# Expert slots that look up and gather their token rows instead of having them scattered, and a reordered first stage

## The chip, the cores and the metric

The kernel runs on the eight cores of one Trainium2 chip. The time is device microseconds of the slowest core; a profile shows one execution on one core in detail. Cores 0 to 3 compute for the first image and 4 to 7 for the second. Every core computes all of layer 0 for its image, and a quarter of the rows of layer 1.

## The reference, cut to what matters

```python
x = x + _L0_conv_ref(_ln_c(x), ...)                  # attention over 48 x 48 positions
t = _to_tokens(x)
t = t + _L0_ffn_ref(_ln_t(t), ...)                   # experts: below
... layer 1 in the same manner ...

def _L0_ffn_ref(x, Wr, br, ln_g, ln_b, W1, b1, W2, b2):
    probs = softmax(xt @ Wr + br)                    # 8 experts, 2304 tokens of 256 channels an image
    top_p, top_idx = top_k(probs, 2)
    weights = top_p / top_p.sum(-1)
    xe = xn * ln_g[e] + ln_b[e]
    y = gelu(xe @ W1[e] + b1[e]) @ W2[e] + b2[e]     # hidden size 1024
    out = sum over the two chosen experts of weights * y
```

## The kernel before, in words

The program is a chain of stages. Each is a block in which the five engines have programs of their own, synchronised by semaphores. At a block's end all engines meet. The order inside an engine's program is written out by hand, so a wait holds everything behind it on that engine. SP issues plain DMAs in its program's order; GpSimd issues the indirect ones. All of GpSimd's DMAs go through one queue (q0 in the profile), all of SP's through another (q1).

**First stage** (`first_project`). Six chunks of 384 tokens. Per chunk: GpSimd adds the two channel halves (`add_channels`), TensorE sums them (`mean`), VectorE subtracts (`centre`), ScalarE squares, TensorE sums (`variance`), ScalarE takes the root, VectorE inverts, TensorE spreads, VectorE scales (`normalise`). Then the result is split in two 16-bit parts: ScalarE makes the high one (`norm_high`), GpSimd the low one (`norm_low`). `queries_keys` on TensorE needs both. GpSimd and ScalarE also split six weights in the same manner. GpSimd's last six instructions fill rows 96 to 127 of three query buffers, a small tile and two key buffers of 32 x 9216.

**Attention** (`softmax_attention`) has 18 units. At units 2 to 11 SP also issues ten transfers of zeros to `x_sorted` in HBM, a table of 25 x 256 slots of 1048 bytes.

**Routing** picks two experts for each token. **The sort** (`dispatch`): a token goes to two slots. The slots of an expert are consecutive, in tiles of 256; 25 tiles suffice for any routing. TensorE counts each token's rank in its expert (`rank_ps`) and turns the tokens from channel-major to rows (`x_ps`, L1841); ScalarE copies the rows out (L1856); VectorE computes the slots (L1877 to L1893), the weight rows of each tile (`w_row`, L1894 to L1899) and the tiles' first bias (`tile_bias`, L1900 to L1908). Each row has six 32-bit notes ahead of its 256 channels (two 16-bit parts each): its two slots, where its outputs go, and its two weights. GpSimd scatters each of the 18 row tiles twice (L1917), loads the weights of tiles 0 and 1 between (L1922), waits until all scatters have landed, and ends.

**The tile loop** (`sorted_experts`): for each of 25 tiles SP loads 256 rows (four buffers), TensorE turns them back (`turn`, L2008), VectorE casts, TensorE multiplies by W1 (48 products of 256 columns), ScalarE applies gelu and splits, TensorE multiplies by W2 (48 more). VectorE finds in the row's notes which slot it stands in (`take_note`, five small operations), scales the output (L2091), and GpSimd scatters it to `y_rows` (L1982). GpSimd also loads the weights three tiles ahead (L1970), 2.1 MB a tile, once the tile that used the buffer has its products. TensorE's order is: turn of tile j+1, hidden products of j, output products of j-1.

**Adding back** (`add_tokens`): SP fetches the two outputs of each token, chunk by chunk (L2307). TensorE first turns the routing weights of all six chunks (`w_ps`, two buffers), ScalarE copying each out (`turned_weights`, L2352). Then per chunk VectorE adds the two outputs (`combine`, L2359), TensorE turns the sum and adds the bias product (`t_ps`, L2342 and L2344), and VectorE adds it to `x_cm` (L2364).

## Time and profile before

| | |
|---|---|
| median of three timed runs | 1500.87 us (1495.5 to 1504.99) |
| the profiled execution's own time | 1495.6 us |
| its span on the slowest core, core 7 | 1493.8 us |
| spans of the eight cores | 1479.1 to 1493.8 us |
| TensorE busy | 1267.0 us (85%) |
| VectorE busy | 914.1 us (61%) |
| ScalarE busy | 831.6 us (56%) |
| GpSimd busy | 797.1 us (53%) |
| sort, from core 7's trace | 738.6 to 798.7 us |
| tile loop | 798.7 to 1083.6 us |
| adding back | 1093.9 to 1117.6 us |

The span runs from the first to the last instruction of a core; the time stands a little above it. Busy shares are averages over stages that are bound by different things, so what a change is worth must be read in its stage. The instructions that issue DMAs from SP are not counted as busy; GpSimd's indirect ones show the time in which their descriptors are written, and the data move later. The granted clock of TensorE has two levels here, 2.4 GHz (1.00) and 1.2 GHz (0.50).

### The profile page before, as it was taken

The page shows a single profiled execution, that of the slowest core. Times are in us where ns is not written, and L with a number is a line of the kernel's source. Part 1 is how long each engine was busy: PE and PEld are TensorE (multiplying, and loading weights), DVE is VectorE, ACT ScalarE, POOL GpSimd, SP SyncE. Part 2 cuts the span into 40 slices and gives each one's busy share as a digit, 9 for nine tenths or more (in the row PEclk, how much of TensorE's full clock was granted, in tenths as well). Part 3 has the DMA queues.
Part 4 walks back from the last instruction along what each step waited for, and adds up shares of the span by engine and source line. Part 5 has one row for each costly group of instructions (what it writes and reads, how often), then busy time and mean ns, then how long its engine had stood idle before and what let it go on. Part 6 is the DMA issues. An engine that isn't in the chain of part 4 may idle for free. (4 is left out here: it accounts for less than half of the span.)

```text
span 1493.8 us, 50252 instructions; the slowest of 8 cores (1479.1 to 1493.8 us)
## 1 busy us (share of the span) xinstructions
PE 1267.0 (85%) x22115; PEld 998.2 (67%) x22115; DVE 914.1 (61%) x1691; ACT 831.6 (56%) x1332; POOL 797.1 (53%) x566
## 2 busy tenths in 40 slices
PE   6958999899999999996814999999948569998687
PEld 4614687878876776763503898989845368886566
DVE  3557878777777877813612555555436746666467
ACT  3404868788688888971413556565515545554134
POOL 3343578888677987973271232222213479950154
PEclk9957999999999999998756999999967889999779
DMA  5660134232423233211555677777333941121030
GB/s 150 188 147 2 44 93 137 86 90 87 141 93 109 87 96 102 64 38 37 195 162 169 213 238 255 227 253 230 142 136 101 222 107 46 46 50 41 0 100 31
...
## 3 DMA queue, kind: packets, MB, share of 16 engines
...
## 5 line engine op out<-in xcount | busy, mean ns | idle before, releaser
L1289 DVE TENSOR_REDUCE part_max<-m_ps 128x1 f32<-128x512 f32 (+1 forms) x720 | 418.1, 632 | 129.2 <-PE m_ps L1117 127.2
L1262 ACT ACTIVATE prob<-s_ps 128x1024 f32<-128x1024 f32 x324 | 330.7, 1025 | 106.1 <-PE s_ps L1135 104.7
L1365 POOL TENSOR_TENSOR prob<-prob 128x1024 f32<-128x1024 f32 x108 | 256.6, 2381 | 143.7 <-ACT prob L1262 117.2
L1117 PE MATMUL m_ps<-ks,qs 96*32 96x512 f16 (+1 forms) x2880 | 282.6, 374 | 18.0 <-PEq L98 11.5
L1135 PE MATMUL s_ps<-qs,ks 128*32 128x256 f16 x5184 | 232.7, 276 | 21.2 <-ACT prob L1262 9.5
L1147 PE MATMUL acc_ps<-prob,vs 128*32 128x256 f32 x2592 | 229.4, 384 | 2.1 <-issue 1.7
L1135 PEld LDWEIGHTS s_ps<-qs,ks 128*32 128x32 f16 x5184 | 177.2, 98 | 66.3 <-ACT prob L1262 15.2
L1495 PE MATMUL s_ps<-qs,ks 124*32 124x192 f16 x3520 | 135.7, 248 | 26.3 <-PEq L98 19.6
L2055 ACT ACTIVATE h<-h_ps,tile_bias 128x256 f32<-128x256 f32 x200 | 92.0, 460 | 107.2 <-PE h_ps L139 107.1
L1117 PEld LDWEIGHTS m_ps<-ks,qs 96*32 96x32 f16 x2880 | 111.5, 98 | 57.1 <-DVE part_max L1289 24.4
L1573 DVE TENSOR_SCALAR kept<-s_ps 128x768 f32<-128x768 f32 x110 | 105.2, 957 | 70.3 <-PE s_ps L1495 70.3
L1552 ACT ACTIVATE kept<-s_ps 128x768 f32<-128x768 f32 x110 | 89.3, 812 | 92.8 <-PE s_ps L1495 92.8
L1508 PE MATMUL acc_ps<-kept,vs 128*32 128x192 f32 x1760 | 133.5, 327 | 6.4 <-issue 5.4
L1495 PEld LDWEIGHTS s_ps<-qs,ks 124*32 124x32 f16 x3520 | 112.1, 96 | 38.2 <-issue 29.5
L1147 PEld LDWEIGHTS acc_ps<-prob,vs 128*32 128x32 f32 x2592 | 107.8, 110 | 43.8 <-ACT taken_sb L1200 6.3
L2103 DVE TENSOR_TENSOR hl<-h,hh 128x256 f16<-128x256 f32 x200 | 85.0, 425 | 73.2 <-ACT hh L2060 73.2
L1970 POOL DMA_INDIRECT w<-w_scratch,w_row x23 | 22.5, 979 | 183.9 <-PE y_ps L2035 183.4
L137 PE MATMUL h_ps<-x,w 128*128 128x256 f16 x400 | 110.2, 276 | 0.6 <-ACT h L2055 0.6
L138 PE MATMUL h_ps<-x,w 128*128 128x256 f16 x400 | 110.2, 275 | 0.0
L139 PE MATMUL h_ps<-x,w 128*128 128x256 f16 x400 | 110.1, 275 | 0.0
L2033 PE MATMUL y_ps<-w,hh 128*128 128x256 f16 x400 | 109.0, 273 | 0.0
L2034 PE MATMUL y_ps<-w,hh 128*128 128x256 f16 x400 | 109.0, 273 | 0.0
...
## 6 DMA issues: line engine op xcount, KB each, us to landing
...
x_sorted<-zero SPq DMA_DIRECT2D x10, 655.0 KB, 11.3
...
v_scratch<-v_tok SPq DMA_DIRECT2D x12, 384.0 KB, 4.5
picked<-y_rows SPq DMA_DIRECT2D x12, 384.0 KB, 7.9
...
```

The source lines that it names most:

```text
L137: pe.matmul(out, w_hi, x_hi, start=first, stop=False)
L138: pe.matmul(out, w_hi, x_lo, start=False, stop=False)
L139: return pe.matmul(out, w_lo, x_hi, start=False, stop=last)
L1117: mm = pe.matmul(m_ps[quarter * HD:(quarter + 1) * HD, n % BANKS, 0:size], qs[unit % Q_RING][0:3 * HD, h, first:first + HD], ks[unit // Q_ ...
L1135: mm = pe.matmul(s_ps[i % 2][quarter * HD:(quarter + 1) * HD, h], ks[unit // Q_UNITS][:, h, first:first + HD], qs[unit % Q_RING][:, h], st ...
L1147: mm = pe.matmul(acc_ps[h * HD:(h + 1) * HD, 0:QB], vs[unit // Q_UNITS][:, kt, h * HD:(h + 1) * HD], prob[:, i % PROBS, h], start=kt == 0, ...
L1262: act.activation(prob[:, i % PROBS], s_ps[i % 2][:], ACT.Exp, scale=SCALE).then_inc(weighed, 1)
L1289: dve.tensor_reduce(part_max[:, b, h * Q_TILES + tile, run:run + 1], m_ps[:, n % BANKS, 0:KEY_RUNS[run][1]], AX.X, ALU.max).then_inc(item_ ...
L1365: pool.tensor_tensor(prob2[:, pair % 2], prob[:, i % PROBS], prob[:, (i + 1) % PROBS], ALU.add).then_inc(paired, 1)
L1495: mm = pe.matmul(out.rearrange("p (b t) -> p b t", b=OWN_ROWS // BAND), ks[:, g * QUAD + h, key:key + CELL], queries_of(qs[:, g * QUAD + h ...
L1508: mm = pe.matmul(acc_ps[h * HD:(h + 1) * HD, p % 2, 0:QUERIES], vs[:, row * CELLS + col, g * P + h * HD:g * P + (h + 1) * HD], kept[:, n % ...
L2033: pe.matmul(out, hh[:, b, m, tok], w2(j % W_RING, 0, m), start=m == 0, stop=False)
```

## The change

The table `x_sorted`, its clearing, the scatters into it and the notes go. `dispatch` stores each token once, as a plain row of 1024 bytes, in `x_rows` (SP, six stores). VectorE writes each slot as 128 times a high part plus a low part, and makes two one-hot tables, the high one multiplied by the token's row number plus one. TensorE multiplies and sums them, so that for each slot the number of its token comes out (`row_ps`); the numbers above 1920 go by a sum of their own. From it VectorE makes `source` (row to gather) and `target` (row of `y_rows`) for all slots at once. GpSimd gathers tile rows by `source`: tiles 0 and 1 in `dispatch`, the rest in the loop, from the same queue as weights and scatters. `w_row` is made ahead of the slots, and tile 0's weights are loaded first. There is no wait for landing at `dispatch`'s end. In the loop the outputs are copied unscaled; `add_tokens` weighs them, the second on ScalarE, the first on VectorE while adding. In the first stage chunk 1 moves behind chunk 0's normalisation on three engines, the first low part moves from GpSimd to VectorE, and each fill follows a chunk's other work on GpSimd. The four row buffers, the rows and the one-hot tables lie in the memory of `raw`.

```diff
+ROW_RING = 4
+RUN_TILES = (NCH - 1) * SUB
+RUN_ROWS = RUN_TILES * P
+SLOT_TILES = TILES * HALVES
+ROUND_TO_P = 1.5 * 2.0 ** 23 * P
...
             mean(0)
-            mean(1)
             variance(0)
             spread(0)
+            mean(1)
...
             squares(0)
             deviation(0)
-            squares(1)
             weight_high(0)
             norm_high(0)
+            squares(1)
             weight_high(1)
...
+            def norm_low(c):
+                dve.wait_ge(x_high, c + 1)
+                dve.tensor_tensor(xl[:, :, chunk[c]], centred[:, :, chunk[c]], xh[:, :, chunk[c]], ALU.subtract).then_inc(x_low, 1)
...
             centre(0)
             add_squares(0)
-            centre(1)
             invert(0)
             normalise(0)
+            norm_low(0)
+            centre(1)
             add_squares(1)
...
             weight_low(0)
-            norm_low(0)
             weight_low(1)
             add_channels(2)
...
-            pool.wait_ge(x_low, NCH)
-            pool.wait_ge(w_low, len(weights))
-            for n, (operand, value) in enumerate(rows):
-
-                pool.wait_ge(rows_set, n)
+                operand, value = rows[c]
+                pool.wait_ge(both_ready, min(c + 4, NCH))
+                pool.wait_ge(x_low, min(c + 2, NCH))
+                pool.wait_ge(w_low, min(c + 2, len(weights)))
                 pool.memset(operand, value).then_inc(rows_set, 1)
+                pool.wait_ge(rows_set, c + 1)
...
-                    sp.wait_ge(zero_set, 1)
-                    sp.dma_start(cleared[v - 2], zero[:].unsqueeze(1).broadcast_to(list(cleared.shape[1:]))).then_inc(zeros_stored, 16)
...
+        @block.sync
+        def _(sp):
+            for c in range(NCH):
+                sp.wait_ge(rows_ready, (c + 1) * SUB)
+                sp.dma_start(rows_of(x_rows, c), token_rows[:, c * SUB:(c + 1) * SUB]).then_inc(rows_stored, 16)
...
+                pe.wait_ge(low_made, s + 1)
+                pe.wait_ge(number_made, s + 1)
+                for t in range(TT):
+                    run = t // RUN_TILES
+                    mm = pe.matmul(row_ps[:, run, s], lows[:, s, t], numbered[:, s, t],
+                                   start=t % RUN_TILES == 0, stop=t in (RUN_TILES - 1, TT - 1))
+            mm.then_inc(numbers_summed, 1)
...
-                dve.tensor_reduce(notes[:, :, 4 + s], weighing[:, s], AX.X, ALU.add).then_inc(noted, 1)
+                dve.tensor_reduce(token_w[:, s], weighing[:, s], AX.X, ALU.add).then_inc(weighted, 1)
...
                                    first[:].unsqueeze(1).broadcast_to([P, TILES, E]), ALU.is_ge))
             then(dve.tensor_reduce(owner[:], begun[:], AX.X, ALU.add))
             then(dve.scalar_tensor_tensor(out=row32[:], in0=owner[:], scalar=float(P), in1=own_row.broadcast_to([P, TILES]),
                                           op0=ALU.mult, op1=ALU.add))
             dve.tensor_copy(w_row[:], row32[:]).then_inc(w_row_ready, 1)
+            then(dve.scalar_tensor_tensor(out=place[:], in0=first[:].unsqueeze(1).broadcast_to([P, TT, E]), scalar=float(SLOTS),
...
+                                          in1=rank_ps[:, 0:TT * E].rearrange("p (t e) -> p t e", e=E), op0=ALU.mult, op1=ALU.add))
+            for s in range(2):
+                then(dve.tensor_tensor(picked[:], place[:], hots[s][:], ALU.mult))
+                then(dve.tensor_reduce(slot[:, s], picked[:], AX.X, ALU.add))
+            then(dve.tensor_scalar(slot_high[:], slot[:], 0.25 - P / 2, None, ALU.add))
+            then(dve.tensor_scalar(slot_high[:], slot_high[:], ROUND_TO_P, None, ALU.add))
+            then(dve.tensor_scalar(slot_high[:], slot_high[:], -ROUND_TO_P, None, ALU.add))
+            then(dve.tensor_tensor(slot_low[:], slot[:], slot_high[:], ALU.subtract))
+            dve.wait_ge(numbers_set, 3)
+            for s in range(2):
+                dve.tensor_tensor(highs[:, s], high_number[:].unsqueeze(1).broadcast_to([P, TT, SLOT_TILES]),
+                                  slot_high[:, s].unsqueeze(2).broadcast_to([P, TT, SLOT_TILES]), ALU.is_equal).then_inc(high_made, 1)
+                dve.tensor_tensor(lows[:, s], low_number[:].unsqueeze(1).broadcast_to([P, TT, P]),
+                                  slot_low[:, s].unsqueeze(2).broadcast_to([P, TT, P]), ALU.is_equal).then_inc(low_made, 1)
+                dve.wait_ge(high_made, s + 1)
+                dve.tensor_tensor(numbered[:, s], highs[:, s], row_number.unsqueeze(2).broadcast_to([P, TT, SLOT_TILES]),
+                                  ALU.mult).then_inc(number_made, 1)
+            dve.wait_ge(numbers_summed, 1)
+            then(dve.tensor_scalar(beyond[:], row_ps[:, 1], 0.0, float(RUN_ROWS), ALU.is_gt, ALU.mult))
+            then(dve.tensor_tensor(beyond[:], beyond[:], row_ps[:, 1], ALU.add))
+            then(dve.tensor_tensor(row1[:], beyond[:], row_ps[:, 0], ALU.add))
+            then(dve.tensor_tensor(row[:], row1[:, 0], row1[:, 1], ALU.add))
+            then(dve.tensor_scalar(spare[:], row[:], -1.0, 0.0, ALU.add, ALU.max))
+            dve.tensor_copy(source[:].rearrange("p j h -> p (j h)"), spare[:]).then_inc(source_ready, 1)
+            dve.wait_ge(source_ready, 1)
+
+            then(dve.tensor_scalar(second[:], row1[:, 1], 0.0, float(N), ALU.is_gt, ALU.mult))
+            then(dve.scalar_tensor_tensor(out=second[:], in0=row[:], scalar=-1.0, in1=second[:], op0=ALU.add, op1=ALU.add))
+            then(dve.tensor_scalar(spare[:], row[:], 0.0, None, ALU.is_equal))
+            then(dve.tensor_tensor(spare[:], spare[:], spare_row[:], ALU.mult))
+            then(dve.tensor_tensor(second[:], second[:], spare[:], ALU.add))
+            then(dve.tensor_copy(target[:].rearrange("p j h -> p (j h)"), second[:]))
             then(dve.tensor_tensor(begun[:], owner[:].unsqueeze(2).broadcast_to([P, TILES, E]),
                                    expert_number.unsqueeze(1).broadcast_to([P, TILES, E]), ALU.is_equal))
...
-            for t in range(TT):
-                pool.wait_ge(rows_ready, t + 1)
-                for s in range(2):
-                    pool.indirect_dma_start(x_sorted, bass.IndirectOffsetOnAxis(ap=slot[:, s, t:t + 1], axis=0),
-                                            rows[:, t], None).then_inc(scattered, 16)
-                if t in W_TILES:
-                    j = W_TILES.index(t)
-                    pool.wait_ge(w_row_ready, 1)
-                    pool.indirect_dma_start(w[:, j], None, w_dram, bass.IndirectOffsetOnAxis(ap=w_row[:, j:j + 1], axis=0)
-                                            ).then_inc(w_in[j], 16)
-            pool.wait_ge(scattered, 16 * 2 * TT)
-
-
...
+            for out, size, step, base, by_row in ((high_number, SLOT_TILES, P, 0, 0), (low_number, P, 1, 0, 0), (spare_row, SLOT_TILES, P, 2 * N + 1, 1)):
+                pool.iota(out[:], pattern=[[step, size]], base=base, channel_multiplier=by_row,
+                          allow_small_or_imprecise_dtypes=True).then_inc(numbers_set, 1)
+            pool.wait_ge(w_row_ready, 1)
+            load_weights(pool, w, w_in, w_dram, w_row, 0)
+            pool.wait_ge(source_ready, 1)
+            pool.wait_ge(rows_stored, 16 * NCH)
+            gather_rows(pool, rows, rows_in, x_rows, source, 0)
+            load_weights(pool, w, w_in, w_dram, w_row, 1)
+            gather_rows(pool, rows, rows_in, x_rows, source, 1)
...
+def rows_of(table, c):
+
+    if c < NCH - 1:
+        return table[0:RUN_ROWS].rearrange("(p t) c -> p t c", p=P)[:, c * SUB:(c + 1) * SUB]
+    return table[RUN_ROWS:N].rearrange("(p t) c -> p t c", p=P)
+
+
+def load_weights(pool, w, w_in, w_dram, w_row, j):
+
+    pool.indirect_dma_start(w[:, j % W_RING], None, w_dram, bass.IndirectOffsetOnAxis(ap=w_row[:, j:j + 1], axis=0)
+                            ).then_inc(w_in[j % W_RING], 16)
+
+
+def gather_rows(pool, rows, rows_in, x_rows, source, j):
+
+    for half in range(HALVES):
+        pool.indirect_dma_start(rows[:, j % ROW_RING, half], None, x_rows, bass.IndirectOffsetOnAxis(ap=source[:, j, half:half + 1], axis=0)
+                                ).then_inc(rows_in[j % ROW_RING], 16)
+
...
-
             for j in range(W_AHEAD, W_RING):
-                load(j)
+                load_weights(pool, w, w_in, w_dram, w_row, j)
+            for j in range(2, ROW_RING):
+                gather_rows(pool, rows, rows_in, x_rows, source, j)
             for j in range(TILES):
+                if j + ROW_RING < TILES:
+                    pool.wait_ge(turned, j + 1)
+                    gather_rows(pool, rows, rows_in, x_rows, source, j + ROW_RING)
                 if j + W_RING < TILES:
                     pool.wait_ge(y_made, HALVES * (j + 1))
-                    load(j + W_RING)
-                pool.wait_ge(y_ready, HALVES * (j + 1))
-                pool.wait_ge(targeted, j + 1)
+                    load_weights(pool, w, w_in, w_dram, w_row, j + W_RING)
+                pool.wait_ge(y_ready, j + 1)
                 for half in range(HALVES):
                     pool.indirect_dma_start(y_rows, bass.IndirectOffsetOnAxis(ap=target[:, j, half:half + 1], axis=0),
                                             y[:, j % 2, half], None).then_inc(y_stored[j % 2], 16)
...
                 b = j % 2
-                pe.wait_ge(rows_in[j % ROW_RING], 16 * (j // ROW_RING + 1))
...
                 dve.wait_ge(y_stored[j % 2], 16 * HALVES * (j // 2))
-                for half in range(HALVES):
-                    dve.tensor_scalar(y[:, j % 2, half], y_ps[:, j % 2, half * C:(half + 1) * C], note[:, j, half, 1:2], None, ALU.mult
-                                      ).then_inc(y_ready, 1)
+                dve.tensor_copy(y[:, j % 2].rearrange("p h c -> p (h c)"), y_ps[:, j % 2]).then_inc(y_ready, 1)
 
...
                 pe.wait_ge(w_ready, c + 1)
-                pe.wait_ge(combined, c + 1)
...
         def _(act):
+            def scale_second(c):
+                act.wait_ge(fetched[c], 32)
+                for t in range(c * SUB, (c + 1) * SUB):
+                    act.activation(picked[:, 1, t], picked[:, 1, t], ACT.Copy, scale=token_w[:, 1, t:t + 1]).then_inc(scaled, 1)
+
+            scale_second(0)
             for c in range(NCH):
+                if c + 1 < NCH:
+                    scale_second(c + 1)
                 act.wait_ge(w_turned, c + 1)
...
-                dve.tensor_tensor(picked[:, 0, rows], picked[:, 0, rows], picked[:, 1, rows], ALU.add).then_inc(combined, 1)
+                for t in range(c * SUB, (c + 1) * SUB):
+                    dve.wait_ge(scaled, t + 1)
+                    dve.scalar_tensor_tensor(out=picked[:, 0, t], in0=picked[:, 0, t], scalar=token_w[:, 0, t:t + 1], in1=picked[:, 1, t],
+                                             op0=ALU.mult, op1=ALU.add).then_inc(combined, 1)
 
```

## Rows read from the trace of the kernel before

**Rows 1.** Stretches: us, busy PE, PEld, DVE, ACT, POOL; clock, DMA, GB/s.
```profile
80.00:90.00 10.00, 0.00 (x0) 0.00 (x0) 0.00 (x0) 0.00 (x0) 9.89 (x2) 0.57 0.39 90
738.60:798.70 60.10, 11.14 (x123) 9.94 (x123) 11.76 (x36) 9.03 (x18) 37.11 (x38) 0.60 0.50 150
798.70:1083.60 284.90, 277.04 (x2600) 247.61 (x2600) 153.51 (x400) 160.57 (x401) 68.95 (x72) 0.98 0.66 216
...
1093.90:1117.60 23.70, 16.19 (x102) 14.52 (x102) 12.30 (x17) 2.60 (x6) 1.42 (x2) 0.69 0.58 201
```

**Rows 2.** GpSimd's timeline, sort: start, us, line, operation [idle before].
```profile
744.23 1.14 POOL L1917 DMA_INDIRECT x_sorted<-rows,slot  x1 [22.12 <-ACT rows L1856]
...
790.36 0.96 POOL L1917 DMA_INDIRECT x_sorted<-rows,slot  x1 [0.27 <-issue]
798.79 0.18 POOL L1966 IOTA own_slot<- 128x50 f32 x1 [7.47 <-POOLq L98]
```

**Rows 3.** VectorE's timeline, sort.
```profile
740.97 0.22 DVE L1884 TENSOR_REDUCE first<-earlier 128x8 f32<-128x64 f32 x1
...
743.34 0.36 DVE L1894 TENSOR_TENSOR begun<-sort_numbers,first 128x200 f32<-128x200 f32 x1
...
747.77 4.41 DVE L1906 TENSOR_TENSOR bias_parts<-begun,bias_all 128x200 f32<-128x200 f32 x8
752.21 1.82 DVE L1908 TENSOR_REDUCE tile_bias<-bias_parts 128x200 f32<-128x1600 f32 x1
```

**Rows 4.** TensorE's timeline, start of the tile loop.
```profile
803.55 1.03 PE L2008 MATMUL x_ps<-ident,rows 128*128 128x128 f16 x8 [52.88 <-DMA rows<-x_sorted]
...
806.80 0.42 PE L137 MATMUL h_ps<-x,w 128*128 128x256 f16 x1
...
814.47 0.61 PE L2008 MATMUL x_ps<-ident,rows 128*128 128x128 f16 x8
```

**Rows 5.** GpSimd's timeline, first stage and start of the next.
```profile
20.10 0.99 POOL L638 TENSOR_TENSOR both<-x_cm 128x384 f32<-128x384 f32 x1
...
71.15 2.95 POOL L676 MEMSET qs<- 32x1024 f16 x3
...
74.35 15.60 POOL L676 MEMSET ks<- 32x9216 f16 x2
90.27 0.65 POOL L1358 MEMSET zero<- 128x655 f32 x1 [0.31 <-POOLq L98]
```

**Rows 6.** Timelines of ScalarE, TensorE, VectorE and SP, adding back.
```profile
1096.66 0.86 ACT L2352 ACTIVATE turned_weights<-w_ps 72x384 f16<-72x384 f32 x2 [22.40 <-PE w_ps L2332]
...
1102.51 0.48 PE L2342 MATMUL t_ps<-turned_weights,b_parts 72*128 72x384 f16 x1 [3.29 <-DVE picked L2359]
...
1116.58 0.96 DVE L2364 TENSOR_TENSOR x_cm<-t_ps,x_cm 128x768 f32<-128x768 f32 x1 [1.10 <-PE t_ps L2344]
...
1096.16 6.17 SPq L2307 DMA_DIRECT2D picked<-y_rows  x10
```

**Rows 7.** DMA of chunk 4's fetch, us to landing; all fetches' landing.
```profile
picked<-y_rows SPq DMA_DIRECT2D x2, 384.0 KB, 9.0
...
DMA to landing us min/median/max: 4.7/7.9/9.6
```

**Rows 8.** Stretches (as rows 1): ends of sort and tile loop.
```profile
794.00:798.70 4.70, 0.00 (x0) 0.00 (x0) 0.00 (x0) 0.00 (x0) 0.00 (x0) 0.50 0.00 1
1087.30:1093.80 6.50, 0.00 (x0) 0.00 (x0) 0.00 (x0) 0.00 (x0) 0.00 (x0) 0.50 0.00 0
```

**Rows 9.** DMA issues, us to landing: loop; then the last scatter.
```profile
y_rows<-y,target POOLq DMA_INDIRECT x44, 7.5
w<-w_scratch,w_row POOLq DMA_INDIRECT x23, 9.1
...
y_rows<-y,target POOLq DMA_INDIRECT x1, 2.4
```

**Rows 10.** GpSimd's timeline, one tile of the loop.
```profile
903.28 0.98 POOL L1970 DMA_INDIRECT w<-w_scratch,w_row  x1 [7.48 <-PE y_ps L2035]
```

140 lines of the change are left out of this document (49 added, 91 removed).

## The prediction

> **What bounds the kernel now.** I read the profile from coarse to fine. The stage table comes first [rows 1]: of a span of 1493.8 us, 284.9 us are the tile loop of the experts, in which TensorE is busy for 277.0 us at a granted clock of 0.98. Only TensorE work or a late input can lengthen that loop. The 60.1 us of the sort before it are the opposite case: TensorE is busy 11.1 us, VectorE 11.8, ScalarE 9.0, GpSimd 37.1. The 23.7 us in which the expert outputs are added back are mixed. GpSimd's timeline of the sort [rows 2] shows the owner of its end: 36 scatters start from 744.23 to 790.36 (two weight loads between them), one per 1.23 us, and the next stage's first GpSimd instruction is at 798.79. VectorE's last instruction there starts at 752.21 and takes 1.82 us [rows 3]. TensorE's timeline then has 52.88 us of idle ahead of the first turn of token rows, released by the row load; the first expert product is at 806.80 [rows 4]. So the sort is bound by GpSimd's issue rate plus the end of its last scatter. In the first stage [rows 5] GpSimd fills the key and query rows from 71.15 to 89.95 and no other engine is busy from 80 to 90 [rows 1]; it owns that end too.
>
> **The sums.** They are made against core 7's profiled execution, span 1493.8 us, time 1495.6. The median of the three timed runs is 1500.87, 5.3 above it; I carry the difference over to the median.
>
> **First stage.** Fills now follow each chunk. Three query fills (2.95 us) and the small one (0.13) go into gaps of 4 us and more ahead of the later chunks. The two key fills, 15.60 us, stay behind the last chunk's low parts (their turns come at chunks 4 and 5). So 3.1 us leave the end. Prologue: the first low part moves to VectorE (about 0.95 us, as the 128x768 operation in [rows 6]) and chunk 1 no longer stands ahead of chunk 0's variance. Queries and keys could start 3.3 us earlier, but TensorE's second mean waits for GpSimd's third channel sum (20.10 to 21.09). That stands behind the second weight's low part, and this one behind ScalarE's work on chunk 1, which now waits for the moved low part. I get 20.2 in place of 21.1. Bounds 0 and 3.3; I take 0.8, nearest to the row. **-3.9 us**, if the stage's last stores have landed by 86; they are issued before 80, and a landing takes up to 9.6 [rows 7], so up to 3 us of it could go. The ten clears of the sorted table and their fill stand in a stage with DMA to spare; nothing at their units is late. 0 (from +2 to -3).
>
> **The sort.** What leaves is 36 scatters. What comes:
> - the weight-row table is made first: from 741.2 four small operations (two of 128x200 at 0.36 and a gap of 0.04) to 742.4, so the first weight load goes at 742.4, ahead of everything, where it stood behind eight scatters.
> - slots: five operations of 0.34, then four of about 0.22, to 744.9.
> - one-hot tables on VectorE. From the 128x200 form (0.36) and the 128x768 form (0.96) an element costs 1.05 ns: 128x900 takes 1.1, 128x2304 takes 2.6. Twice (1.1 + 2.6 + 1.1) = 9.6, less 0.4 of overlap: 754.1. Bound below: half of it, if 16-bit output went faster, which no row shows.
> - TensorE: 36 products with 128 columns of weights. In [rows 4] eight take 1.03, that is 0.11 each at the 1.2 GHz level. Only the second 18 stand behind VectorE: 1.9 us and 0.2 of handover, 756.2.
> - six small operations, 1.4: the source table is ready at 757.6.
> - six stores of 0.39 MB from SP, the last after ScalarE's last copy at about 752; landing between 4.7 and 9.6 us, as the fetches of that size in [rows 7] do, and the first weight load's 2.1 MB runs beside them: 756.7 to 761.6, I take 758.
> - GpSimd: two gathers, one weight load, two gathers, 1.24 each [rows 2]: 764.2. VectorE's remainder: six small operations 1.3, 128x200 0.4, 0.25, eight in 4.41, 1.9 [rows 3]: 765.9.
>
> **Where the stall goes.** There is no wait for landing at the end any more. But in the profile a stage that ends on GpSimd's indirect DMAs ends late: after the last data of the scatters, 4.70 us without traffic at the sort's end, 6.50 us at the expert loop's end [rows 8], where a stage without such DMAs (the first) has 0.32 [rows 5]. Whether the stage's end itself waits for outstanding indirect DMAs, no row shows, because both stages wait before it. If it does, the second gather sets it: it is queued behind the second weight load on the same queue. In the loop a scatter issued 1.2 to 2.5 us after a load lands at 7.5 us, the load at 9.1, while the last scatter alone takes 2.4 [rows 9]: they land together, the small one last. So the load from 760.5 lands at 769.6, the gather at about 770.6, and the stage ends 4.7 us later at 775.3. If it does not wait, the stage ends near 768. From a stage's first row turn to the first product it was 3.26 us [rows 4], and rows are there already, so the turn comes 0.2 after the start: first product at 778.8 in the one case, about 771.8 in the other (there the second turn waits for its gather, to 771.0). Before: 806.80. **-28.0 or -35.0.** Both late ends lie 4.7 and 6.5 us behind the last data, whatever was issued last, so I take the wait: -28.0.
> The Trainium skill, "DMA: Bandwidth & Descriptors", section "Anatomy of one DMA", fits a GpSimd DMA with 2.0 us plus bytes over 436 GB/s: an estimate of 6.8 us for the 2.1 MB load, and a sum 2.3 us better. The row says 9.1; the measurement decides.
>
> **The tile loop.** Row loads leave SP's queue and join weights and scatters on GpSimd's. Per tile GpSimd had 7.48 us idle, then a load and two scatters of 1.24 each, 10.9 us in all [rows 10]; two gathers take 2.5 of it, and they come between a scatter and the next load, which still goes when its products are made. A load has 10.9 + 0.5 us until its tile, and lands after 9.1: 2.2 of cover. Five note operations per tile leave VectorE, for which TensorE does not wait. 0; the last output copy is one operation for two, about -0.2. The third and fourth gathers are behind the third weight load; with it issued at the stage's start they land about 10 us later, as the first tile's products at the low clock end (806.80 to 814.47 [rows 4]): no loss.
>
> **Adding back.** Weighing moves here: three ScalarE copies and three VectorE operations of 128x256 per chunk instead of one of 128x768. The order on ScalarE matters more. Before, its six copies of turned weights began at 1096.66 and waited for no fetch. Now copy c stands behind the scaling of chunk c+1, and TensorE's loop that turns all weights comes ahead of its first output product and for its last part waits for copy 3. Copy 3 stands behind chunk 4's scaling, so behind chunk 4's fetch: ten transfers are issued from 1096.16 over 6.17 us, chunk 4's second at 1100.5, landing 9.0 [rows 7] later, 1109.5. Scaling 1.3, copy 0.5, turn 0.4: output products start at 1111.8 instead of 1102.51 [rows 6]. From there to the last addition's end at 1117.54 it took 15.0 us (the first products at the 1.2 GHz level, granted clock 0.5, as they will be). They will take about as long: VectorE needs 1.2 + 0.9 a chunk where it had 1.8, under TensorE's 3.2 at first. **+9.5** (bounds +4, if fetches land like the fastest at 4.7, and +12).
>
> Net: -3.9 - 28.0 - 0.2 + 9.5 = -22.6; 1500.9 - 22.6 = **1478**.
>
> **Rivals.**
> 1. The stage's end does not wait for outstanding gathers: for it, nothing in the code asks for them; against it, the late ends of [rows 8]. -29.6: 1471.
> 2. The late fetch in the last stage costs little, because with less traffic chunks land sooner; against it, nothing else moves beside those fetches already. With rival 1's end: 1466.
> 3. The head start is eaten: stores of rows, first load and gathers share the DMA engines and the source table comes late, both gathers wait to about 765, and stage end and first product slip by 8, with +12 at the end: 1489, no change.
> 4. Slower: on the one queue of GpSimd the gathers hold up the weight loads in the loop. It decides once a load lands later than 11.3 us after its issue. 38 us lost over 22 tiles are 1.7 us a tile, so landings of 13.0 us give 1516. Against it: 9.1 in the median. The Trainium skill, "DMA: Bandwidth & Descriptors", section "Queues, rings and completion order", speaks for it: engines take turns between queues but work through one ring in order, so what leaves SP's queue loses its own turn. By that rule the trace agrees: [rows 9] has a scatter at 7.5 us behind a load and at 2.4 without one.
> That the scatters were not what held TensorE up can be left out: no other engine works from 754.03 on [rows 3].
>
> **How the numbers follow.** Forecast (1472 to 1485 with its own bounds) 0.45, rival 1 0.27, rival 2 0.08, rival 3 0.14, rival 4 0.06. A measurement tells about 1% from no change: below 1486 is faster. A tenth of the forecast counts as same, a third of rival 3 as faster. Faster 0.80, same 0.15, slower 0.05. The range leaves out half of rival 2, part of rival 3 and rival 4: 1465 to 1488.
>
> **What would show it.** First stage: the second key fill ends near 86. Sort: numbers summed near 756, the first gather near 758, the next stage 11 or 4 us after the last gather's issue, which parts forecast from rival 1. Loop: loads landing at about 9 us and no idle of TensorE on weights or rows (rival 4). Last stage: TensorE idle until chunk 4 has been scaled, some 18 us after the stage's start. The prediction is wrong if that idle is missing, if the one-hot operations take half or double, or if TensorE idles in the loop.

## The result and the profile after

| | before | after |
|---|---|---|
| median, first chip | 1504.99 us (5 runs) | 1485.46 us (5 runs) |
| the runs behind the ratio, first chip | 1495.5 to 1506.4 us (4 runs) | 1475.5 to 1485.5 us (3 runs) |
| ratio, first chip | | 0.9879, interval 0.9835 to 0.9923 |
| ratio, second chip (run e1_same, same kernel) | | 0.9931, interval 0.9881 to 0.9982 |

The forecast was 1478 us, in a range of 1465 to 1488; as a ratio to 1500.9 that is 0.985. Both chips gave a smaller gain than that, and both intervals lie below 1. The first chip's median lies inside the range; the second chip's ratio, 0.9931 of 1500.9, would be 1490.5, just outside it. In some executions of any of these kernels the cores of one die, or of both, are granted a lower clock and take longer, so ratios and times below are from the other executions, and the profile after is that of e1_same, the same kernel run again, because the first chip's was taken at the lower clock.

The view to begin with is the list of spans and mean granted clocks of the cores (e1_same). Before, the spans were 1479.1 to 1493.8.

```profile
core 1: 1494.6 us, clock 0.922
...
core 7: 1457.5 us, clock 0.924
die 0 (median of its cores): 1483.6 us, clock 0.924
die 1 (median of its cores): 1461.2 us, clock 0.923
```

Cores 4 to 7 gained 27 us against the median of before (1487.8), cores 0, 1 and 3 little or nothing (1483.1, 1494.6, 1484.2), and the slowest core sets the time. To find the stage, I read the same landmarks in all eight traces: the end of the last key fill, the first instruction of the attention, the sort and the adding back, the first and last product of the tile loop, the first output product. Medians over the cores, us:

| stretch | before | after | after, cores 0 to 3 | forecast |
|---|---|---|---|---|
| last fill ends at | 90.0 | 89.1 | 87.2 to 90.4 | -3.9 |
| attention and routing, to the sort's start | 645.3 | 638.0 | 635.4 to 642.5 | 0 |
| sort's start to first expert product | 67.0 | 35.3 | 35.2 to 35.6 | -28.0 |
| first to last expert product | 275.9 | 287.4 | 287.7 to 323.7 | -0.2 |
| last product to adding back | 11.6 | 7.7 | 7.6 to 7.8 | 0 |
| adding back to first output product | 7.1 | 16.4 | 15.2 to 16.0 | +9.3 |
| from there to the last addition's end | 13.9 | 14.7 | 14.5 to 14.8 | +0.2 |

So the total is near the forecast with terms that are not. What I had not forecast is some 11 us more of tile loop on every core, and up to 48 on some.

**The sort**, core 7, e1_same: timelines of GpSimd, VectorE and TensorE (start, us, line, operation, idle before). They answer [rows 2 to 4]; the sort starts at 724.8.

```profile
728.85 1.27 POOL L1978 DMA_INDIRECT w<-w_scratch,w_row  x1 [3.58 <-DVE w_row L1911]
744.30 0.96 POOL L1985 DMA_INDIRECT raw<-x_rows,source  x1 [14.17 <-DMA x_rows<-raw]
...
749.49 0.94 POOL L1985 DMA_INDIRECT raw<-x_rows,source  x1 [0.27 <-issue]
757.19 0.94 POOL L1978 DMA_INDIRECT w<-w_scratch,w_row  x1 [6.75 <-POOLq L101]
```
```profile
739.01 1.09 DVE L1928 TENSOR_TENSOR numbered<-highs,sort_numbers 128x900 f16<-128x900 f16 x1
...
742.25 0.19 DVE L1936 CAST source<-spare 128x50 int32<-128x50 f32 x1
```
```profile
740.24 0.62 PE L1869 MATMUL row_ps<-numbered,raw 128*128 128x50 f16 x18 [1.51 <-DVE numbered L1928]
756.74 1.01 PE L2051 MATMUL x_ps<-ident,raw 128*128 128x128 f16 x8 [15.88 <-PEq L101]
...
759.97 0.42 PE L140 MATMUL h_ps<-x,w 128*128 128x256 f16 x1
```

After the sort's start: tables done 15.3 (forecast 15.4), numbers summed 16.1 (17.5), source table 17.6 (18.9), first gather 19.5 (19.3), last gather issued 25.6 (25.5), next stage 31.9 (36.6), first product 35.2 (40.1). The chain is as forecast up to the stage's end. That end came 6.3 us after the last gather's issue, not 11: the gather's last signal arrived at 756.02, about where the forecast had it (31.2 after the sort's start, forecast 31.9), and TensorE's first turn began 0.7 later, where the forecast had put 4.7.

**The tile loop**, stretches of core 1 and of core 7, each about from its first to its last product (columns as [rows 1]):

```profile
760.10:1083.50 323.40, 288.61 (x2584) 248.18 (x2582) 128.65 (x248) 164.21 (x400) 112.86 (x115) 0.97 0.62 188
```
```profile
757.00:1046.50 289.50, 278.73 (x2594) 248.19 (x2592) 130.25 (x249) 160.44 (x401) 115.11 (x117) 0.98 0.71 211
```

Core 1 moved fewer bytes a second (188 GB/s) at a lower busy share (0.62) than core 7: its DMA engines were not short of time. TensorE was idle for 35 us. It was also busy for about 10 us longer than on core 7, at a mean granted clock of 0.97 against 0.98, for the same products; the last kernel below does them in 274.2 us at 1.00.

### The profile page after: what moved, and what is told of

Its sections match the earlier page's. It is cut to its first block and busy times, and to the rows that moved or that the text cites. A ratio compares the mean times of both kernels' runs of the same rounds, so it can differ in the third digit from the quotient of the medians.

```text
span 1635.4 us, 50172 instructions; the slowest of 8 cores (1593.6 to 1635.4 us)
## 1 busy us (share of the span) xinstructions
PE 1483.0 (91%) x22151; PEld 1163.4 (71%) x22151; DVE 917.7 (56%) x1571; ACT 854.0 (52%) x1350; POOL 808.2 (49%) x580
## 3 DMA queue, kind: packets, MB, share of 16 engines
q0 software_dynamic: 8400, 65.54, 12.6%
## 5 line engine op out<-in xcount | busy, mean ns | idle before, releaser
L1263 ACT ACTIVATE prob<-s_ps 128x1024 f32<-128x1024 f32 x324 | 331.7, 1024 | 173.2 <-PE s_ps L1136 170.8
L1118 PE MATMUL m_ps<-ks,qs 96*32 96x512 f16 (+1 forms) x2880 | 326.6, 420 | 11.2 <-PEq L101 7.0
L1136 PE MATMUL s_ps<-qs,ks 128*32 128x256 f16 x5184 | 270.5, 307 | 7.5 <-ACT prob L1263 5.3
L1148 PE MATMUL acc_ps<-prob,vs 128*32 128x256 f32 x2592 | 270.1, 437 | 0.2 <-ACT taken_sb L1201 0.2
L1136 PEld LDWEIGHTS s_ps<-qs,ks 128*32 128x32 f16 x5184 | 214.3, 108 | 51.3 <-ACT prob L1263 7.8
L1495 PE MATMUL s_ps<-qs,ks 124*32 124x192 f16 x3520 | 169.7, 275 | 20.0 <-PEq L101 19.2
L1508 PE MATMUL acc_ps<-kept,vs 128*32 128x192 f32 x1760 | 169.7, 373 | 0.8 <-DVE den L1564 0.5
L1495 PEld LDWEIGHTS s_ps<-qs,ks 124*32 124x32 f16 x3520 | 146.2, 109 | 30.5 <-issue 19.5
L140 PE MATMUL h_ps<-x,w 128*128 128x256 f16 x400 | 122.9, 307 | 0.7 <-ACT h L2098 0.7
L141 PE MATMUL h_ps<-x,w 128*128 128x256 f16 x400 | 122.9, 307 | 0.0
L142 PE MATMUL h_ps<-x,w 128*128 128x256 f16 x400 | 122.8, 307 | 0.0
L2078 PE MATMUL y_ps<-w,hl 128*128 128x256 f16 x400 | 122.1, 305 | 0.0
L2076 PE MATMUL y_ps<-w,hh 128*128 128x256 f16 x400 | 122.1, 305 | 0.0
L2077 PE MATMUL y_ps<-w,hh 128*128 128x256 f16 x400 | 122.1, 305 | 0.0
```

Source lines behind the costliest of these rows:

```text
L140: pe.matmul(out, w_hi, x_hi, start=first, stop=False)
L141: pe.matmul(out, w_hi, x_lo, start=False, stop=False)
L142: return pe.matmul(out, w_lo, x_hi, start=False, stop=last)
L1118: mm = pe.matmul(m_ps[quarter * HD:(quarter + 1) * HD, n % BANKS, 0:size], qs[unit % Q_RING][0:3 * HD, h, first:first + HD], ks[unit // Q_ ...
L1136: mm = pe.matmul(s_ps[i % 2][quarter * HD:(quarter + 1) * HD, h], ks[unit // Q_UNITS][:, h, first:first + HD], qs[unit % Q_RING][:, h], st ...
L1148: mm = pe.matmul(acc_ps[h * HD:(h + 1) * HD, 0:QB], vs[unit // Q_UNITS][:, kt, h * HD:(h + 1) * HD], prob[:, i % PROBS, h], start=kt == 0, ...
```

## The experiments

"Loop" is always first to last expert product; "before" the runs of the kernel before on the same chip.

### Turned weights first (e2_turn_first)

```diff
-            scale_second(0)
             for c in range(NCH):
-                if c + 1 < NCH:
-                    scale_second(c + 1)
                 act.wait_ge(w_turned, c + 1)
...
+            for c in range(NCH):
+                scale_second(c)
```

> The changed kernel with ScalarE's six copies of turned weights ahead of all scaling of fetched rows. If the wait of the turned weights for chunk 4's fetch is what lengthens adding back, TensorE's first output product comes about 9 us earlier and the kernel is 8 to 9 us faster than the changed one (ratio to the kernel before 0.979 to 0.982). If VectorE's three operations per chunk or the fetches set that stage's length, it gains at most 2 us.

The first output product comes 7.8 us after the stage's start instead of 16.4, where before had 7.1. So the order on ScalarE is 8.6 of that term's 9.3 us, as the prediction had it. The time did not show the gain that was expected: ratio 0.9908 (0.9866 to 0.9951) against 0.9931 for e1_same, two intervals that overlap, with a loop of 296.3 in the median. Cores 0 to 3 now all lost time there (303.3 to 320.9).

### The old first stage (e3_old_first)

```diff
+            mean(1)
             variance(0)
             spread(0)
-            mean(1)
...
+            pool.wait_ge(x_low, NCH)
+            pool.wait_ge(w_low, len(weights))
```

The whole first stage is that of before, the rest that of the change.

> The changed kernel with the first stage of the kernel before. Forecast: the stage's last fill ends at about 90 instead of 86, 3.9 us later, of which 3.1 are the query fills and 0.8 the order at the start. Rival: the fills ahead of later chunks push those chunks' sums on GpSimd, so both kernels end within 1 us of each other.

The last fill ended at 90.1 against 89.1, so the new first stage is worth 1.0 us and not 3.9 (one run, 1484.91 us). The reason is in the views of core 7: TensorE's timeline and a stretch of e1_same, then the same two views of e3_old_first.

```profile
16.39 0.34 PE L140 MATMUL qk_ps<-xh,wqk 128*128 128x384 f16 x1 [1.64 <-DVE xl L601]
...
20.83 1.65 PE L428 MATMUL mean_ps<-both,ones 128*128 128x384 f32 x2 [3.29 <-POOL both L646]
22.27 0.53 PE L140 MATMUL qk_ps<-xh,wqk 128*128 128x384 f16 x1
```
```profile
20.80:28.80 8.00, 7.97 (x25) 4.48 (x26) 2.52 (x5) 1.98 (x4) 1.19 (x5) 0.50 0.00 0
```
```profile
19.22 0.50 PE L140 MATMUL qk_ps<-xh,wqk 128*128 128x384 f16 x1 [3.93 <-POOL xl L645]
...
22.72 0.53 PE L140 MATMUL qk_ps<-xh,wqk 128*128 128x384 f16 x1
...
23.31 0.33 PE L142 MATMUL qk_ps<-xh,wqk 128*128 128x384 f16 x1
```
```profile
23.30:28.00 4.70, 4.70 (x35) 3.44 (x34) 3.01 (x7) 2.47 (x5) 0.00 (x0) 1.00 0.00 0
```

Queries and keys do start 2.8 us earlier (16.39 against 19.22), and their first six products take 0.33 us each. Then TensorE stops for 3.29 us until GpSimd's third channel sum, is granted the lower of its two levels, 1.2 GHz, until 28.8, and a product takes 0.53 us. With the old order its stop of 3.93 us comes ahead of 19.22; it then works on without one, its products take 0.53 us until about 23.1, and from 23.3 it has 2.4 GHz and 0.33 us. So the second channel mean starts only 0.4 us earlier than with the old order (20.83 against 21.27), and the lower clock lasts 5.5 us longer. Every later chunk is 2.5 to 2.6 us late (last low part at 71.83, in e3_old_first 69.21), and that eats most of the 3.1 us of moved fills. The cores of e1_same differ in the same way: on 0, 2 and 6 the slow products end by 24.3 and the last low part ends at 71.3 to 72.0; on the other five they last until 28.1 to 29.6, and it ends at 73.0 to 74.5. The rival, that the moved fills push the later channel sums, is out: after that stop TensorE waits for no channel sum in the stage, on any core of e1_same, and never over 0.5 us for anything.

### No drain at the sort's end (e4_no_drain)

```diff
-    def block(self, clears_itself=False):
+    def block(self, clears_itself=False, no_drain=False):
...
-        with self.nc.Block() as block:
+        with self.nc.Block(no_gpsimd_drain=no_drain) as block:
...
-        block = ctx.enter_context(core.block())
+        block = ctx.enter_context(core.block(no_drain=True))
```

> The changed kernel with GpSimd's drain left out at the end of the sort alone. If the stage's end waits for GpSimd's outstanding indirect DMAs or for writing off their descriptors (forecast, 6 to 11 us after the last gather is issued), the next stage now starts when VectorE ends, and the first expert product comes 3 to 7 us earlier. If the drain costs nothing by itself (rival 1), nothing moves by more than 1 us.

Core 7's timelines of GpSimd and TensorE at the sort's end:

```profile
753.18 0.95 POOL L1985 DMA_INDIRECT raw<-x_rows,source  x1 [0.27 <-issue]
755.65 0.94 POOL L1978 DMA_INDIRECT w<-w_scratch,w_row  x1 [1.52 <-POOLq L101]
```
```profile
755.21 1.01 PE L2051 MATMUL x_ps<-ident,raw 128*128 128x128 f16 x8 [10.71 <-PEq L101]
761.53 1.03 PE L2051 MATMUL x_ps<-ident,raw 128*128 128x128 f16 x8 [5.30 <-DMA raw<-x_rows,source]
```

The next stage starts 1.1 us after the last issue, where it took 6.3. So GpSimd's drain at the stage's end, which this run leaves out, is what holds the end. Most of the gain goes to the next wait, as the prediction's rival 1 had it: the second turn waits for its gather until 761.5. From the sort's start to the first product it took 34.0 us in the median against 35.3, a gain of 1.3 where 3 to 7 was expected. The traces also show what the drain waits for. In e1_same, core 7, the last gather's last signal comes at 756.02 and the drain ends at 756.31. In every trace after the change that has the drain and that landing, 55 cores in 12 runs, the drain ends 0.29 us behind the landing, whether the gather landed 6.3 or 8.4 us after its issue. So it waits for the outstanding gathers.

### Spread spare rows (g1_spread)

Of the 6400 slots 1792 hold no token. In the change they all gather row 0.

```diff
...
+            then(dve.tensor_scalar(empty[:], row[:], 0.0, None, ALU.is_equal))
+            then(dve.tensor_tensor(empty[:], empty[:], own_source[:], ALU.mult))
+            then(dve.tensor_tensor(spare[:], spare[:], empty[:], ALU.add))
```

> One part is changed: spare slots, which all gather row 0 in the changed kernel, gather rows spread over the table (44 times the slot tile plus the partition); three small VectorE operations more, 0.6 us at the start. Their values are never added back. The changed kernel's tile loop is 287.4 us in the median of the cores (275.9 before) and 303 to 324 on cores 0, 1 and 3, three of its last tiles take 13 to 17 us on every core, and gathers land up to 19 us after issue. Theory A, one row read thousands of times makes such gathers slow and the weight loads behind them in GpSimd's queue with them: no gather lands later than 10 us, the long last tiles go back to 11, the loop to 276 to 280 on every core, the time to 1471 to 1479 where before has 1500. Theory B, any gather in that queue delays the loads, whatever it reads: the last tiles stay at 13 us and more and the loop at 285 or more. Theory C, both: the last tiles shorten, the slow cores stay above 295.

Cores 4 to 7 had loops of 275.0 to 279.3 us (e1_same 286.6 to 287.2), and the long tiles at the end are gone: in e1_same, core 7, three of them took 14.4, 15.1 and 12.1 us instead of 10.9. The views of gathers and of weight loads, landings in us min/median/max on core 7, loop; first e1_same, then g1_spread:

```profile
DMA to landing us min/median/max: 5.3/6.3/18.8
```
```profile
DMA to landing us min/median/max: 5.1/6.0/7.3
```

And two stretches of core 7, e1_same, a load and then a gather of nothing but spare slots:

```profile
986.00:993.00 7.00, 4.46 (x45) 3.89 (x43) 2.67 (x4) 0.86 (x3) 2.17 (x3) 1.00 0.95 287
994.00:999.00 5.00, 5.00 (x33) 3.85 (x32) 1.28 (x3) 3.44 (x8) 1.95 (x2) 0.66 1.01 44
```

The DMA engines are busy throughout both, moving 287 GB/s in the first and 44 in the second. Weight loads, 9.5 us in the median on this core, land up to 18.5 us after their issue, where g1_spread has 10.9 at most. On cores 4 to 7 this is theory A shown. The Trainium skill, "DMA: Bandwidth & Descriptors", section "Queues, rings and completion order", has each DMA engine take up what stands in one ring in order; the trace agrees: the load that was issued at 990.3, behind a gather of spare slots that landed at 1001.5, landed at 1008.8, 18.5 us after its issue.

Cores 0 and 1 kept loops of 308.3 and 316.6, cores 2 and 3 had 285.6 and 288.4. The time was 1484.61, a ratio of 0.984 (0.9783 to 0.9896). So theory C holds: there is a second cause, on cores 0 to 3 in this run.

### Rows by SP (g2_sp_rows)

```diff
-            for j in range(2, ROW_RING):
-                gather_rows(pool, rows, rows_in, x_rows, source, j)
...
-                if j + ROW_RING < TILES:
-                    pool.wait_ge(turned, j + 1)
-                    gather_rows(pool, rows, rows_in, x_rows, source, j + ROW_RING)
...
+                at = j * SLOTS % N
+                sp.dma_start(rows[:, j % ROW_RING], x_rows[at:at + SLOTS, :].rearrange("(h p) c -> p h c", p=P)
+                             ).then_inc(rows_plain[j % ROW_RING], 16)
```

> One part is changed: in the tile loop the rows of tiles 2 to 24 come by plain loads from SP's queue, as before, instead of gathers in GpSimd's queue. The rows are then those that stand at these places and not the tile's own, so the values are others; the work is the same. Theory A (the repeated row) and theory B (gathers in the queue) both put the loop back to 276 to 278 us on every core, weight loads landing at 9 to 10 us and never above 12.5. If the loop stays at 285 or more, neither the gathers nor the row they read is the cause, and it is something else that the change moved: the cores' alignment in time or the unscaled outputs.

This kernel looks up no row of a tile's own after tile 1, so only its times mean something. Cores 0, 1 and 4 to 7 had loops of 273.7 to 277.8 us. (On cores 2 and 3 the mean clock was 0.87 and their loops are not read.) Both causes are in the gathers. This run also parts them from the scatters and weight loads, which are the same. A second finding: the stretch from the last product to the adding back went back to 11.4 us. GpSimd's timelines, first e1_same, then g2_sp_rows:

```profile
1054.76 0.31 POOL L2342 MEMSET b_rows<- 72x256 f32 x1 [4.14 <-POOLq L101]
```
```profile
1048.50 0.31 POOL L2347 MEMSET b_rows<- 72x256 f32 x1 [7.91 <-POOLq L101]
```

So the 3.9 us won there hang on how rows are loaded, not on the scatters. The drain there took 2.3 us in e1_same and 6.0 in g2_sp_rows, although all scatters had landed when it began. Why it is shorter after gathers stays open.

### Five weight buffers (g3_deeper)

```diff
-W_RING, W_AHEAD = 3, 2
+W_RING, W_AHEAD = 5, 2
...
+            w = [w_own[:, n] for n in range(W_OWN)] + [spare_raw[:, n * 2 * W_RUN:(n + 1) * 2 * W_RUN].bitcast(F16) for n in range(W_RING - W_OWN)]
```

> One part is changed: five weight buffers instead of three (the two new ones lie in memory that is free in the loop), so a load is issued five tiles ahead and has 33 us and more until its tile instead of 11.4. The gathers stay as they are. If late landings are single delays (A or B), they are covered: the loop goes to 276 to 279 us on every core and the time to 1473 to 1481. If the loads lack bandwidth on the slow cores (a load's data take longer than a tile's 10.9 us on average), depth does not help there: cores 0, 1 and 3 stay above 295, and only the three long last tiles shorten.

Cores 4 to 7 had loops of 277.7 to 282.3 us, so depth covers most of the late landings; cores 0 to 3 had 288.7 to 303.0. The two times were 1490.1 and 1492.45. With two more buffers, TensorE on cores 0 and 1 still waited, and it waited for ScalarE (8.3 and 11.4 us in the longest groups of waits). So the second cause is no late weight.

### The clears put back (g4_clears)

```diff
+                if 2 <= v < 2 + CLEAR_RUNS:
+                    sp.wait_ge(zero_set, 1)
+                    sp.dma_start(cleared[v - 2], zero[:].unsqueeze(1).broadcast_to(list(cleared.shape[1:]))).then_inc(zeros_stored, 16)
```

> One part is put back: the ten transfers of zeros at attention's units 2 to 11 (into a table that nobody reads) and their 0.65 us fill. Attention to sort took 645.3 us before and 638.0 in the changed kernel (medians of the cores), where my forecast had 0. If the clears cost it: 644 to 646 here. If it is anything else (the first stage's reordering, placement in memory): 637 to 639.

Attention and routing took 647.5 us in the median of the cores of this one run (645.3 before; 638.0 in e1_same, 638.1 to 640.3 in the six other runs so far without the clears). The ten transfers of zeros and their fill cost the 7 us, and more. They stood in SP's queue, 655 KB each, landing in 11.3 us before; query loads behind them landed 8.5 us after issue before, 8.9 here and 6.7 in e1_same. The idle time of TensorE ahead of the scores that no engine ended (`s_ps`, core 7, us 100 to 620) was 12.6 us before, 12.9 here and 7.2 in e1_same. That late query loads are how the clears cost time fits this, but is argued, not shown.

### The second cause, and two ways around it (h1_spaced, h2_best)

What stops TensorE on core 1? e1_same, timelines of TensorE, ScalarE and GpSimd:

```profile
927.29 0.27 PE L142 MATMUL h_ps<-x,w 128*128 128x256 f16 x1
...
931.59 0.27 PE L142 MATMUL h_ps<-x,w 128*128 128x256 f16 x1
934.83 0.28 PE L140 MATMUL h_ps<-x,w 128*128 128x256 f16 x1 [2.96 <-ACT h L2098]
```
```profile
930.50 0.47 ACT L2098 ACTIVATE h<-h_ps,tile_bias 128x256 f32<-128x256 f32 x1 [0.79 <-PE h_ps L142]
931.01 0.42 ACT L2103 ACTIVATE hh<-h 128x256 f16<-128x256 f32 x1
934.30 0.47 ACT L2098 ACTIVATE h<-h_ps,tile_bias 128x256 f32<-128x256 f32 x1 [2.87 <-remote]
```
```profile
927.06 0.94 POOL L1978 DMA_INDIRECT w<-w_scratch,w_row  x1 [8.83 <-PE y_ps L2078]
928.27 1.00 POOL L2031 DMA_INDIRECT y_rows<-y,target  x1 [0.27 <-issue]
929.54 0.99 POOL L2031 DMA_INDIRECT y_rows<-y,target  x1 [0.27 <-issue]
930.80 0.99 POOL L1985 DMA_INDIRECT raw<-x_rows,source  x1 [0.27 <-issue]
932.05 0.96 POOL L1985 DMA_INDIRECT raw<-x_rows,source  x1 [0.27 <-issue]
```

TensorE makes seven of the eight hidden products by 931.9 and then waits for ScalarE to free a buffer. ScalarE takes its fourth only at 934.30, though TensorE made it at about 929.9, and nothing on this core explains the wait: that is what "remote" means here. The semaphore that counts hidden products shows it directly: on this core its rises come in bunches, long after the product's end. The table has, for each core's whole loop, how often a rise came over 0.5 us after the earliest product's end that was still without one, the total and the longest:

| | cores 0 to 3 | cores 4 to 7 |
|---|---|---|
| before, runs of 3 indirect DMAs | 22 to 26 times, 17 to 27 us, longest 2.2 | none |
| e1_same, runs of 5 | 32 to 42 times, 58 to 79 us, longest 4.3 | none |
| g1_spread, runs of 5 | 26 to 40 times, 57 to 76 us, longest 4.1 | none on two, 3 and 7 us |
| g2_sp_rows, runs of 3 | 16 to 27 times, 12 to 35 us, longest 2.7 | none on two, 1 and 2 us |
| g3_deeper, runs of 5 | 31 to 40 times, 60 to 73 us, longest 5.8 | none |
| h1_spaced, runs of 3 and single ones | 3 to 20 times, 2 to 16 us, longest 2.1 | none |
| i1_final, runs of 3 and 2 | 23 to 31 times, 26 to 35 us, longest 2.1, once 5.4 | none |

Of the 200 rises of a loop up to 15 are missing from the trace of a core with late signals, and none from that of a core without, so single counts are good to a few; the 5.4 of i1_final stands on a core without 11 of them, where ScalarE never started over 1.5 us after its product. ScalarE's starts tell the same as the rises: after waiting, it started over 0.5 us behind its product 32 to 48 times a core in e1_same, up to 5.2 us, and 5 to 23 times in i1_final, up to 2.1.

The late signals belong to GpSimd's issuing. Before, on cores 0 to 3, 453 hidden products ended while GpSimd wrote a run of indirect DMAs, and the signals of 109 were late; of the 347 that ended at other times, none was. In e1_same it was 314 of 678 inside the runs and 9 of 122 outside.

In before it was there too, once a tile, mostly about 1 us long; TensorE has four result buffers, 2.6 us of products, so it cost next to nothing. From this came theory D, and the edit of h1_spaced:

```diff
...
+                    pool.wait_ge(h_made, (j + 3) * MT)
+                    gather_half(pool, rows, rows_in, x_rows, source, j + ROW_RING, 0)
+                    pool.wait_ge(y_made, HALVES * (j + 1) + 1)
+                    gather_half(pool, rows, rows_in, x_rows, source, j + ROW_RING, 1)
```

> One part is changed: in the tile loop GpSimd issues its weight load and two scatters as before, then waits until the hidden products of tile j+2 are made for the first gather, and until the first half of the output products of tile j+1 for the second, so that it never writes five indirect DMAs in one run of 6.2 us. The repeated row stays. Theory D, from the traces: on cores 0 to 3 TensorE's signals to ScalarE stand still while GpSimd writes such DMAs in a row. Before, with runs of three, they come up to 1.0 us late and TensorE's four result buffers (2.6 us) hide it; in the changed kernel, with runs of five, 2.4 to 4.1 us late once a tile, and TensorE stops for it. By D the late signals on cores 0 to 3 go back to about 1 us and their loop from 303-324 us to 285-292, where only the repeated row is left, as on cores 4 to 7; the time goes to 1470 to 1480 where before has 1504. Theory E, cores 0 to 3 lack DMA bandwidth for gathers: spacing the issues moves no fewer bytes, the loop stays above 298 there and the time at 1485 to 1495.

Fewer signals were late, and none by more than 2.1 us, as D said. But the loop took 318 to 348 us on all cores. In my edit the second gather for tile j+4 was issued when the turn of that tile was 3 us away; TensorE's timeline in the next run (core 2, same placing) has it once a tile:

```profile
903.72 1.03 PE L2066 MATMUL x_ps<-ident,raw 128*128 128x128 f16 x8 [2.45 <-DMA raw<-x_rows,source]
```

So the time of this run tells D and E not apart; only the count of late signals speaks, and it speaks for D. The times of this chip are of little use as well: cores 4 to 7 ran at a mean clock of 0.89 or less in every kernel, also before.

> The changed kernel with five edits: spread spare rows and spaced gathers in the tile loop; ScalarE's six copies of turned weights ahead of its scaling in the last stage; in the first stage GpSimd's third channel sum ahead of the second weight's low part, and the key fills cut in four, three of them ahead of the chunks 1, 2 and 4. By the measured parts: loop 276 to 279 us on all cores (275.9 before), adding back starts its output products 7 to 8 us after the stage's start (16.4), the last fill is not the last work of the first stage any more, which ends at 80 to 83 instead of 89.1, and its second to sixth chunks come 2.5 us earlier if the stop of TensorE at 17 to 21 us was what cost the clock. Net against the changed kernel on undisturbed cores: -9 (loop), -8.5 (adding back), -7 to -9 (first stage); 1444 to 1458 us where before has 1504, ratio 0.960 to 0.970. If theory E holds, cores 0 and 1 keep 20 to 30 us of loop and the time is 1470 to 1480.

The loop took 320.7 to 333.5 us for the same reason, so the time missed its forecast. The other edits gave what was forecast, or more: the first stage ended at 82.4 instead of 89.6, the first output product came 8.4 us after its stage's start, and with the channel sum moved TensorE had no stop at the second mean. On core 2 its products take 0.33 us from 19.6 us on (e1_same, core 7: from 28.8), and the last low part ends at 68.0 us in the median of the cores instead of 73.2. That fits what the stop had cost. The edits of the first stage:

```diff
+            add_channels(2)
             weight_low(1)
-            add_channels(2)
...
+FILLS = ((4, 5), (6,), (0, 1), (7,), (2, 3), ())
```

(numbers 4 to 7 are half key fills, 3.9 us each, in GpSimd's gaps ahead of chunks).

### The final kernel (i1_final)

It has the first stage and the adding back of h2_best, the spread spare rows, four weight buffers, and the gathers after a pause, also those at the loop's start:

```diff
...
+                if j + 5 < TILES:
+                    pool.wait_ge(turned, j + 2)
+                    pool.wait_ge(h_made, (j + 3) * MT - 1)
+                    gather_rows(pool, rows, rows_in, x_rows, source, j + 5)
```

> As the last kernel, with the gathers placed anew and a fourth weight buffer. There each gather was issued for tile j+4 so late in the tile that TensorE's turn of the rows waited 2.5 us for it in every tile; here GpSimd issues the load and the two scatters, waits until seven of the eight hidden products of tile j+2 are made (by then TensorE's late signals have come through), and then both gathers for tile j+5, ten microseconds and a whole tile ahead of their use. The load is issued four tiles ahead. Theory D (TensorE's signals stand still during a long run of indirect DMAs): runs of three and two, so no signal is over 1.2 us late on cores 0 to 3, the loop is 275 to 281 us on every core (275.9 before, 287 in the median and up to 324 in the changed kernel), the first stage ends at 82 and adding back starts its output products 8 us after its start, as in the last kernel: 1444 to 1458 us where before has 1504, or 50 us under it on the cores of an undisturbed die. Theory E (cores 0 to 3 lack bandwidth for gathers): their loop stays above 295 and the time above 1470.

The ratio to before is 0.9661, interval 0.9586 to 0.9735, from runs of 1451.3, 1453.1 and 1457.8 us, where the best of eleven of before was 1497.8 and their median 1507.3. The changed kernel had 1475 to 1499 on its two chips, and with spread rows 1476 to 1497 on this one. So it beats both kernels. GpSimd's timeline of one tile and the loop's stretch, core 1:

```profile
902.28 0.94 POOL L1986 DMA_INDIRECT raw<-w_scratch,w_row  x1 [2.96 <-PE y_ps L2091]
903.49 1.00 POOL L2040 DMA_INDIRECT y_rows<-y,target  x1 [0.27 <-issue]
904.76 0.99 POOL L2040 DMA_INDIRECT y_rows<-y,target  x1 [0.27 <-issue]
907.82 1.08 POOL L1993 DMA_INDIRECT raw<-x_rows,source  x1 [2.07 <-PE h_ps L144]
909.17 0.96 POOL L1993 DMA_INDIRECT raw<-x_rows,source  x1 [0.27 <-issue]
```
```profile
761.80:1038.60 276.80, 274.22 (x2585) 244.98 (x2583) 129.09 (x248) 161.38 (x400) 114.89 (x115) 1.00 0.64 219
```

With 2.07 us of pause core 1's loop takes 276.9 us instead of 323.7, and all eight take 274.7 to 281.3. Theory E is out: the same gathers run at 219 GB/s where core 1 had 188. No activation of the loop waits for "remote" any more on cores 0 to 3. One forecast of D was too narrow: signals still came up to 2.1 us late, not 1.2, and the four result buffers hid most of that, as before.

### The twin without the pause (i2_twin)

> The twin of the last kernel: everything the same (spread spare rows, four weight buffers, turned weights first, key fills, channel sum first), only the gathers stand where the changed kernel has them, right behind the two scatters, so that GpSimd writes five indirect DMAs in one run. Theory D: on cores 0 to 3 TensorE's signals come 2.4 us late or more once a tile again and their loop takes 288 to 310 us (276.4 to 281.3 in the last kernel), cores 4 to 7 stay at 275 to 277, and the time is 1468 to 1485 where the last kernel had 1451 to 1458 in undisturbed runs. If the fourth buffer was the cure and not the pause, all eight cores stay below 282 and the time at 1451 to 1460.

The late signals came back, but on cores 4 to 7 (29 to 35 times, 56 to 70 us, longest 4.0) and not on 0 to 3, against the forecast. The four had loops of 281.9, 299.8, 289.0 and 300.2 us, and spans of 1447.5 to 1467.6 where all cores of i1_final had 1440.3 to 1451.3. Core 7's waits in the loop (us in total, times, longest):

```profile
ACT h L2106 <- remote: 16.5, 16, 3.1
...
PEld h_ps L142 <- ACT h L2106: 11.9, 9, 3.4
```

Cores 0 to 3 had none of it; their 294.9 to 299.3 is the lower clock they ran at throughout (0.92 in core 0's loop, TensorE busy 293.9 of 295.9 us). The time, 1483 to 1497 us, is theirs and says nothing about the pause. So the fourth buffer was not the cure; the pause was: 294.4 us in the median of the four affected cores without it, 278.9 with it (276.4 to 281.3). The two kernels ran on different chips, so the size of the difference is less sure than its presence; on i1_final's own chip, g3_deeper had five buffers and no pause, and 288.7 to 303.0 us on the affected cores. The other changes between the twins are the gathers at the loop's start, which go with the pause. Which four cores are affected is not fixed: the first chip's trace of the changed kernel also has the late signals on cores 4 to 7 (27 to 47 times, 34 to 71 us) and none on 0 to 3. Whether the chip or the execution decides it, these runs do not tell.

## Why the prediction came out as it did

- **What bounds, and the sort's chain.** Right, within 1.4 us at each step up to the last gather. The stage's end does wait for outstanding gathers (e4_no_drain, and the drain's end 0.29 us behind the landing on 55 cores), so the forecast's choice over rival 1 was right. Its size was not: I took 4.7 us behind the last landing, from an end that followed scatters [rows 8]; behind the last signal of a gather (756.02) the first turn began after 0.7. Core 7 went from 68.1 to 35.2 us, -32.9 where the sum had -28.0. Part is also that the second 18 products took 0.62 us, not 1.9: TensorE was granted 1.00 there, and such a product moves 50 columns (`128x50`) where the turns that gave the price move 128.
- **First stage.** -0.9 instead of -3.9. The order at the start was put at -0.8, the wait for the third channel sum counted by its own length alone. Queries and keys did start earlier, by 2.8 us, and the mean behind that wait by 0.4; but after the stop TensorE was granted 1.2 GHz until 28.8, and every later chunk came 2.5 us late. That step failed. With the sum moved, the stop was gone.
- **Clears, 0 (from +2 to -3).** Failed: -7.3, and 9.5 us when they were put back. "Nothing at their units is late" was read from the engines, not from the query loads behind them in SP's queue, which landed 1.8 us later with the clears than without.
- **Tile loop, -0.2.** The step that failed most: +11.5, and up to +48 on the cores that set the time. By the prediction's own sign, that TensorE idles in the loop, it was wrong here. "They come between a scatter and the next load, which still goes when its products are made" held; a load was issued on time. Two things were missing. Spare slots were never asked for what they read: 1792 reads of one row, 8 to 12 us on cores 4 to 7, which is rival 4's mechanism (it bites when a load lands later than 11.3 us; one landed at 18.5) in three tiles rather than in 22. And lengthening GpSimd's run of indirect DMAs from 3.5 to 6 us delays TensorE's signals on one die. Nothing in the rows showed such a delay: they are of core 7, whose die has none in that trace, and on cores 0 to 3 the four result buffers hid it.
- **Adding back.** +9.3 for the start against +9.3, by the mechanism named (e2_turn_first); from there to the end 14.7 instead of 13.9.
- **Loop's end, not in the sum.** -3.9, bound to how the rows are loaded.

The terms that were missed, -7.3, -3.9 and -3.7 on one side and +11.7 and +3.0 on the other, cancel on the median core (-21.9 against -22.6). They don't on cores 0, 1 and 3, which set the time in e1_same. That the first chip's total lay inside the range is luck in this sense: it came from errors that cancel, and on the second chip it was just outside.
